# ScalarE takes the second half of the early value copies from VectorE

### Which function is being tuned?

```
v    = einsum('bnd,hvd->bnhv', h, value_proj)             # 2048 x 1024 values for each batch item
sim  = einsum('bnkh,bmhk->bnhm', q, k)
attn = softmax(sim * scale, axis=1)
o    = einsum('bnhm,bmhv->bnhv', attn, v)

def fp4_quant_dequant(x):                                 # of w_gate, w_up, w_down too
    xb = x.reshape(shape[:-1] + (shape[-1] // 16, 16))
    scale = maximum(max(abs(xb), axis=-1) / 6.0, 1e-12)
    idx = searchsorted(_MID, abs(xb / scale))
    return (_GRID[idx] * sign(xb) * scale).reshape(shape)
```

### Which lines change?

ScalarE copies both halves of the 9 early tiles. VectorE runs through the remaining weight steps without a copy between them, and makes the modulation rows ahead of step 13. The 7 later tiles are shared as before. The waits on the copies (the quarters' readers, and GpSimd's wait for the values) follow the new counts.

```diff
+        def values_copied(b, i, c):
+
+            if i < EARLY:
+                return v_act.past(b * (NT + EARLY) + 2 * i + c)
+            return v_dve.past(b * (NT - EARLY) + i - EARLY) if c else v_act.past(b * (NT + EARLY) + EARLY + i)
...
             if kind == "v":
-                return v_dve.past(n // 2) if n % 2 else v_act.past(n // 2)
+                tile, c = divmod(n, 2)
+                return values_copied(*divmod(tile, NT), c)
...
         def take_values_act(b, i):
-            tile = b * NT + i
-            act.wait_ge(*v_mm.past(2 * tile))
...
-            act.copy(v_sb[:, i * HV:i * HV + 512], quarter_of(b, "v", 2 * tile)).then_inc(v_act.sem)
+            for c in range(2 if i < EARLY else 1):
+                n = 2 * (b * NT + i) + c
+                act.wait_ge(*v_mm.past(n))
+                act.copy(v_sb[:, i * HV + c * 512:i * HV + (c + 1) * 512], quarter_of(b, "v", n)).then_inc(v_act.sem)
...
         def take_values_dve(b, i):
             tile = b * NT + i
             dve.wait_ge(*v_mm.past(2 * tile + 1))
-            if i == 0:
-                dve.wait_ge(*normalised(b, NG - 1))
...
-            for i in range(EARLY):
-                take_values_dve(b, i)
-                if b == 0 and i == 3:
+            for s in range(step, 18):
+                if b == 0 and s == 13:
                     mod_rows_dve()
-                for s in range(step, min(step + 2, 18)):
-                    weight_step(b, s)
-                step += 2
+                weight_step(b, s)
...
                     if h == 0:
-                        pool.wait_ge(*v_act.past(b * NT + i0 + GROUP - 1))
-                        pool.wait_ge(*v_dve.past(b * NT + i0 + GROUP - 1))
+                        for c in range(2):
+                            pool.wait_ge(*values_copied(b, i0 + GROUP - 1, c))
```

### What did one profiled run look like?

The page is one execution under the profiler, slowest core; times in us unless marked ns, Lnnn a source line. Parts: engine busy times, 40 slices in busy tenths (PEclk is TensorE's granted clock), DMA queues, the critical chain, the costliest instruction groups (busy, mean ns, idle before and its releaser), DMA issues.

```text
span 1694.5 us, 38849 instructions
## 1 busy us (share of the span) xinstructions
PE 1642.9 (97%) x15446; PEld 816.0 (48%) x15446; DVE 1591.1 (94%) x1726; ACT 1364.1 (80%) x2490; POOL 777.4 (46%) x1625
## 2 busy tenths in 40 slices
PE   9999999999999999999999999999999999999998
PEld 8643333333333333663333333333333379999997
DVE  7889999999999999769999999999999879988887
ACT  5389999999999999648999999999999933333332
POOL 3024444444444444303544454566645447545552
PEclk8999999999999999999999999999999999999999
DMA  6102111111111112511111112111111544434420
GB/s 233 63 3 71 51 51 48 45 45 59 60 51 52 47 45 76 159 46 37 46 52 46 45 45 70 51 51 51 46 45 45 154 134 125 149 125 152 151 67 19
DMA packets 83103, 123.15 MB, mean 73 GB/s; under 512 B 4706, under 2 KB 69098, under 8 KB 82922
## 3 DMA queue, kind: packets, MB, share of 16 engines
q1 hardware_dynamic: 82506, 120.15, 22.3%
q10 hardware_dynamic: 416, 0.53, 0.1%
HBM read 74.52 MB, written 46.15 MB: 71 GB/s over the span
## 4 chain that ended last, share of the span: by engine, by line
DVE 65%; PE 30%; ACT 3%; issue 2%; POOL 1%; DMA 0%; ACTq 0%; DVEq 0%; POOLq 0%
DVE nm L1070 60%; PE acc L436 11%; PE slot L436 10%; PE acc L603 6%; ACT e_sb L812 2%; PE slot L659 1%; DVE ost L1083 1%; PE slot L574 1%; DVE v_sb L1030 1%; PE slot L457 0%; PE acc L634 0%; DVE qs L1137 0%; DVE e_sb L1125 0%; DMA v_sb<-in_x 0%; DVE e_sb L1144 0%
## 5 line engine op out<-in xcount | busy, mean ns | idle before, releaser
L1070 DVE TENSOR_REDUCE nm<-slot 128x1 f32<-128x1024 f32 x1024 | 1166.1, 1213 | 7.5 <-PE slot L574 5.3
L812 ACT ACTIVATE e_sb<-slot,nm 128x1024 f32<-128x1024 f32 x1024 | 1136.6, 1112 | 22.9 <-DVE nm L1070 17.9
L603 PE MATMUL acc<-e_sb,vp 64*64 64x512 f32 x8192 | 1060.9, 594 | 6.9 <-DVE ost L1083 4.7
L574 PE MATMUL slot<-stq,stk 64*64 64x512 f16 x4096 | 411.5, 388 | 21.6 <-ACT e_sb L812 21.6
L574 PEld LDWEIGHTS slot<-stq,stk 64*64 64x64 f16 x4096 | 117.6, 103 | 625.7 <-ACT e_sb L812 587.9
L603 PEld LDWEIGHTS acc<-e_sb,vp 64*64 64x64 f32 x8192 | 283.3, 132 | 189.3 <-issue 74.5
L1305 POOL TENSOR_TENSOR dlt<-nm 128x4 f32<-128x4 f32 x128 | 25.6, 200 | 421.3 <-DVE nm L1070 421.3
L812 ACT ACTIVATION_READ_ACCUMULATOR e_sb<-slot,nm 128x1 f32 x1024 | 199.5, 195 | 0.0
L1296 POOL TENSOR_TENSOR vp<-v_sb,fac 128x512 f32<-128x512 f32 x128 | 133.4, 1042 | 10.2 <-POOL fac L1286 0.3
L1282 POOL TENSOR_TENSOR rtot<-tot,mone 128x4 f32<-128x4 f32 x128 | 132.7, 1037 | 10.0
L1276 POOL TENSOR_TENSOR wsum<-cor,ssum 128x8 f32<-128x8 f32 x128 | 25.8, 202 | 234.4 <-ACT cor L840 234.4
(11 more groups left out here) (180 smaller groups left out, 1932.6 us busy)
## 6 DMA issues: line engine op xcount, KB each, us to landing
o_r<-o_heads SPq DMA_DIRECT2D x32, 1024.0 KB, 7.4
stk<-qk_parts SPq DMA_DIRECT2D x128, 128.0 KB
o_heads<-ost_hi SPq DMA_DIRECT2D x64, 256.0 KB, 3.4
o_heads<-ost SPq DMA_DIRECT2D x64, 256.0 KB, 4.1
v_sb<-in_x SPq DMA_DIRECT2D x16, 512.0 KB, 6.6
qk_parts<-e_sb SPq DMA_DIRECT2D x32, 256.0 KB, 2.3
stq<-qk_parts SPq DMA_DIRECT2D x128, 64.0 KB
out<-e_sb SPq DMA_DIRECT2D x32, 128.0 KB, 1.8
```

Of the source, the lines that this page charges most:

```text
L574: mm = pe.matmul(slot[s][side * VD:(side + 1) * VD, c * 512:(c + 1) * 512], stk[c * 64:c * 64 + 64, h % 2, i * P + side * VD:i * P + (side ...
L603: mm = pe.matmul(acc[half * VD:(half + 1) * VD, c * 512:(c + 1) * 512], vp[rows, g % 3, gi, half, :], e_v[rows, j % ERING, n0:n0 + 512], s ...
L812: act.activation(e_v[:, j % ERING, half * 1024:(half + 1) * 1024], slot[u % 3][:, :], ACT.Exp, bias=nm[:, g % 4, i, half:half + 1], accum_ ...
L1070: dve.tensor_reduce(nm[:, g % 4, i, half:half + 1], slot[u % 3][:, :], AX.X, ALU.max, negate=True).then_inc(maxed.sem)
```

### What were the times without the change?

| what | before |
|---|---|
| time, median of 3 (us) | 1693.53 (1693.34 to 1693.56) |
| profiled execution, its own time (us) | 1695.85 |
| span of the profiled execution (us) | 1694.5 |
| PE busy in the span | 97% |
| DVE busy | 94% |
| ACT busy | 80% |
| POOL busy | 46% |

### What was predicted before the run?

TensorE was taken as the bound up to its last value in each preparation, then waiting for VectorE's quantizing. Removing 1.37 + 2.56 = 3.9 us of waiting from 1693.5 us gave 1689.6 us, range 1688.4 to 1691.2 us.

### Faster or slower?

New time over old: 0.9969, so close to no change.

| what | before | after |
|---|---|---|
| time, median (us) | 1696.48 (1693.34 to 1698.71, 15 runs) | 1691.08 (1689.13 to 1692.43, 15 runs) |
| ratio of the times | | 0.9969, 95% interval 0.9962 to 0.9976 |
| span of the profiled execution (us) | 1694.5 | 1689.4 |

The kernel is faster by 0.31%, 4.1 to 6.4 us by the interval. The kernel before, timed again beside the changed one, took 1696.48 us and not the 1693.53 us of its first three runs; so the ratio is what counts. Laid on 1693.53 us it makes 1688.3 us.

What follows compares the result with a forecast made beforehand.

Steps and rivals of the forecast that it cites:

- The bound: Where both preparations end: TensorE bounds up to its last value, then stands still 1.37 and 2.56 us until VectorE quantizes the weight.
- What goes into slack: First preparation: seven VectorE copies, about 4.3 us, leave; quantizing ends near 69.4 us, only 1.37 us of idle time is won.
- The second preparation: End of second preparation: the chain runs through a copy waiting for TensorE's last value; without copies VectorE finishes earlier, winning 2.56 us.
- ScalarE's room: In the preparations: added ScalarE copies take 0.59 us, fit into 2.13 us of idle time ahead of each, free quarters in time.
- The size of the sum: Over both preparations: the idle times 1.37 + 2.56 us add up to 3.9 us of 1693.5, 0.23% less.
- The passing through: Behind the preparations: VectorE's maxima have 7.5 us of idle time in 1024, so an earlier start reaches the end.
- the rival: After the preparations: ScalarE's copies delay exponentials or shift scores, maxima take 4 ns more each, about 1697.5 us; chance 0.04 for slower by over 0.2%.

### Why was the prediction wrong by a small amount?

- **The bound.** It said that TensorE's value products are the bound of both preparations, and that VectorE's late weight quantizing makes TensorE stand still behind them. This held, and it is the main cause of the faster kernel: TensorE's 1.37 and 2.56 us of standing still ahead of the transposes are gone, 3.93 of the 4.53 us that the traces show for the change. With the change in the first preparation alone 1.75 us were won (ratio 0.9985), in the second alone 2.78 us (0.9984). The Trainium skill, "Perfetto Trace Analysis", section Optimization Strategies, says to optimize the engines that hold the matmul engine up when it is idle; the trace agrees, VectorE ended both of these waits.
- **What goes into slack.** It said that quantizing would end near 69.4 us in the first preparation and that only 1.37 of some 4.3 us would count. It ended at 69.05 us, 2.9 us ahead of TensorE's last value product, and about 0.5 us of the difference is the earlier start of this execution. Held.
- **The second preparation.** It said that copies pace VectorE, and that they wait for TensorE's last values. Held, and sharper than it was put: with all nine copies left on VectorE and only the weight steps moved ahead (three behind each copy, in place of two) TensorE stood still no more, and the ratio was 0.9984. There the move to ScalarE was not needed; the order was. For the first preparation this was not tried.
- **ScalarE's room.** It said that copies of 0.59 us fit where ScalarE had stood idle for 2.13 us. With twice the copies ScalarE still waited for TensorE ahead of each of them, mostly 0.77 us and never less than 0.40, and TensorE waited for no engine while it made these values. Held.
- **The size of the sum.** This is the step that failed. The sum took each gain as TensorE's idle time up to the transposes, 1.37 + 2.56 = 3.9 us, and put at nothing what gets shorter behind it. The transposes and first scores became shorter too: 3.18 to 2.79 us in the first preparation and 1.92 to 1.71 us in the second, 0.60 us in all. Of the first, 0.16 us was a quarter of PSUM that a copy behind VectorE's last weight step still held: with only the second halves of the last two early tiles of the first preparation moved to ScalarE these 3.18 us became 3.02, while an idle time of 1.35 us stayed. In each preparation 0.16 us more is overlap: where nothing holds it, TensorE begins the first transpose that long ahead of the (modelled) end of its last value product, and the idle time was counted from that end. About 0.06 us each is left in the first transposes. The sum should have been 4.53 us, for 1689.0 us.
- **The passing through.** It said that an earlier start reaches the end. The second attention starts 5.09 us earlier and the span is 5.1 us shorter. Held; nothing was seen of the rival, by which ScalarE's added copies would delay the exponentials and stretch the maxima by 4 ns each: they took 1211 ns in place of 1213.
- **The measured time.** The ratio 0.9969 (0.9962 to 0.9976) is 4.1 to 6.4 us. The 4.53 us lie in it, the 3.9 us just outside. The 1691.08 us lies in the forecast range of 1688.4 to 1691.2 us only by luck, because both kernels ran longer in these executions; on the 1693.53 us that the forecast started from, the ratio makes 1688.3 us, just outside. Of the 1.3 us between that and the forecast 1689.6 us, 0.6 are the size of the sum; the other 0.7 go with how often the clock was low. Single executions differ by TensorE's granted clock, and at the same mean clock (1.000, 0.999, 0.998, 0.997, 0.996) the median spans of the kernel before (30 of its 35 executions taken later) and of the kernel after (15) lie 4.5, 4.2, 4.8, 4.8 and 4.9 us apart, about the 4.53 us of the traces. The other 5 of those 35 executions of the kernel before were at 0.995, none of the kernel after. Against all 35, whose median was 1695.76 and not 1696.48 us, the kernel after is 4.7 us faster. The change has no visible part in how often the clock is low: at 0.996 or less were 12 of 56 executions of the kernels in which TensorE stands still in the second preparation, and 7 of 37 of those in which it does not. A small part is not excluded by so few.

### What carries over to other kernels?

Look for where the busiest engine stands still and follow that wait back: VectorE has 10.8 us less work here, but the kernel is faster by 4.5 us, as only the time counts by which VectorE's last weight step was later than TensorE. Before moving work to another engine, ask whether the held-up work could simply stand earlier in its engine's order. In the sum, look behind the wait too: releases that were late with it (here a buffer held by a copy queued behind the same late step) lengthen what follows. And count a matrix engine's idle time from start to start, against the same pair of instructions where nothing holds them: from the end in the trace it was 0.16 us too short here, twice. A few executions taken as the start of a forecast can all be fast ones: the three here measured 1693.34 to 1693.56 us, and the next twelve had a median of 1696.55 us.

### What did the runs show of the hardware?

The clock at the start of one execution differs from that of the next: both profiled kernels began at 1.00 with TensorE busy most of the time, then the kernel before ran at 0.50 from about 10 to 20 us and the kernel after from about 9 to 12 us, with the same work ahead. TensorE was busy without a break while the clock was at 0.50, in both. Spans of one kernel differ by 3.3 us (after, 15 executions) to 5.2 us (before, 35), about as much as the whole change.

A standing still of 2.58 us in the second preparation was followed once by a granted clock of 0.50 (1.2 GHz), in the kernel with only the last two tiles' copies of the first preparation moved: from the last value product to the first maximum it then took 746.64 - 740.63 = 6.01 us in place of 4.48. The kernel before and the one with only the first preparation changed stood still as long there and kept their clock of 1.00 in their traces. The Trainium skill, "TensorE: Matmul & The Clock Gate", HAM oscillation, says that idle gaps between matmuls can put the array back on its lower clock; the trace agrees in this one execution, and the two others with the same gap do not show it.
